# A transformer layer with routed experts: blank rows behind each expert's tokens instead of ahead of them, and the waits for the outputs moved from GpSimd to SyncE

## The diff under test

The blank rows at the head of the regions go, all but those of the end region, and each region begins at its row 0. Once the first 7 groups are counted, SyncE writes 640 blank rows (the last group's 512 and 128 more) from each expert's next free row on, and the last group's scatters wait for that. The second round's tiles are counted forward from where the first round stopped. GpSimd issues outputs without waiting for earlier ones, and SyncE waits for the last 15 at the end.

```diff
+    AFTER = GB * S + P
...
+        tail_i = sb("tail_i", [1, E], I32)
...
-        TABLE_1, TABLE_2 = 14, 27
+        TAILS, TABLE_1, TABLE_2 = 1, 16, 27
...
@@ SyncE, start
             sp.wait_ge(consts, CONSTS)
-            for e in range(E + 1):
-                sp.dma_start(routed[e * REGION:e * REGION + P, :], blank[:]).then_inc(blank_in, 16)
+            sp.dma_start(routed[E * REGION:E * REGION + P, :], blank[:]).then_inc(blank_in, 16)
...
@@ SyncE, before the load of the down weights
+            sp.wait_ge(table, TAILS)
+            for e in range(E):
+                tail = sp.value_load(tail_i[0:1, e:e + 1], min_val=e * REGION, max_val=e * REGION + TOKENS - GB * S)
+                sp.dma_start(routed[bass.ds(tail, AFTER), :].rearrange("(c p) n -> p c n", p=P),
+                             spread(blank[:], 1, AFTER // P)).then_inc(tails_in, 16)
+
             sp.wait_ge(s_ready, 4 * (B - 2))
             sp.dma_start(rt_dn.rearrange("p (k n) -> p k n", n=D),
                          rt_down.rearrange("e (k p) n -> p (e k) n", p=P)).then_inc(wr_in, 16)
...
@@ SyncE, tiles
-            sp.wait_ge(blank_in, 16 * (E + 1))
+            sp.wait_ge(blank_in, 16)
...
+            for j in range(TILES - RING, TILES):
+                sp.wait_ge(out_in[j % RING], 16 * (j // RING + 1))
...
@@ GpSimd, scatters
                 if step.startswith("scatter"):
+                    if g == NG - 1 and step == "scatter 0":
+                        pool.wait_ge(tails_in, 16 * E)
...
-            nc.gpsimd.iota(next_row[:], [[REGION, E]], base=P, **ramp).then_inc(consts, 1)
+            nc.gpsimd.iota(next_row[:], [[REGION, E]], base=0, **ramp).then_inc(consts, 1)
...
-            nc.gpsimd.iota(region[:], [[REGION, E]], base=P, **ramp).then_inc(consts, 1)
+            nc.gpsimd.iota(region[:], [[REGION, E]], base=0, **ramp).then_inc(consts, 1)
...
@@ GpSimd, outputs
-            def written(j):
-                pool.wait_ge(out_in[j % RING], 16 * (j // RING + 1))
-
             def write_out(j):
-
-                if 4 <= j <= ROUND1:
-                    written(j - 4)
-                if j == ROUND1:
-                    for i in range(1, 4):
-                        written(j - 4 + i)
                 pool.wait_ge(y_done, j + 1)
...
-            for j in range(TILES - RING, TILES):
-                pool.wait_ge(out_in[j % RING], 16 * (j // RING + 1))
...
@@ VectorE, tables
-                if tiles == ROUND2:
-
-                    entry(nc.vector.scalar_tensor_tensor(out=first[:, 0:E], in0=ntiles[:], scalar=-float(P),
-                                                         in1=next_row[0:1, :], op0=ALU.mult, op1=ALU.add))
-                    entry(nc.vector.tensor_tensor(stride[:], first[:, 1:], first[:, 0:E], ALU.subtract))
...
             def first_table():
 
+                entry(nc.vector.tensor_copy(tail_i[:], next_row[0:1, :]))
+                assert entries[0] == TAILS
                 nc.vector.tensor_copy(first[:, 0:E], region[:])
...
                 entry(nc.vector.scalar_tensor_tensor(out=first[:, 0:E], in0=cnt[:], scalar=float(P), in1=region[:],
                                                      op0=ALU.mult, op1=ALU.add))
+                entry(nc.vector.tensor_tensor(stride[:], first[:, 1:], first[:, 0:E], ALU.subtract))
                 assert entries[0] == TABLE_1
```

More of the change, by code:

```diff
@@ L282, in decoder_layer @@
         blank_in = sem("blank_rows_written")
+        tails_in = sem("blank_rows_behind_written")
         rec_in = [sem(f"tile_landed_{i}") for i in range(RING)]
```

## The computation

```python
def _L0_ffn_ref(hidden_states, gate_w, sh_gate, sh_up, sh_down, rt_gate, rt_up, rt_down):
    x = hidden_states.reshape(-1, h)
    logits = x @ gate_w
    top_id = jnp.argmax(logits, axis=-1)
    xs = x * jax.nn.sigmoid(jnp.max(logits, axis=-1, keepdims=True))
    g = jnp.einsum('th,ehi->eti', xs, rt_gate)
    u = jnp.einsum('th,ehi->eti', xs, rt_up)
    y = jnp.einsum('eti,eih->eth', jax.nn.silu(g) * u, rt_down)
    routed = jnp.einsum('eth,te->th', y, jax.nn.one_hot(top_id, E, dtype=x.dtype))
    shared = _swiglu(x, sh_gate, sh_up, sh_down)
    return (shared + routed).reshape(b, s, h)

x = x + _L0_attn_ref(_layernorm(x), ...)
x = x + _L0_xattn_ref(_layernorm(x), ctx_768, ...)
x = x + _L0_ffn_ref(_layernorm(x), ...)
```

## Where the time went without the edit

| | |
|---|---|
| time, median of 3 runs | 612.64 us (612.51 to 612.65) |
| time of the profiled execution | 612.87 us |
| its span in the trace | 611.1 us |
| busy: PE, DVE, ACT, POOL | 576.1, 429.8, 432.4, 312.7 us |
| chain that ended last: PE, ACT, DVE, POOL, issue, DMA | 65%, 16%, 10%, 3%, 3%, 1% |
| DMA moved | 23.70 MB, mean 39 GB/s |
| tile loads (`prob<-routed`), to landing | 39 of 128.5 KB, median 2.3 us |
| outputs (`out_dram`), to landing | 39, median 2.3 us |

### Profiler output for the unedited kernel

How to read it: one execution, slowest core, us unless ns; L and a number is a source line. 1 busy time by engine, 2 the same in 40 slices (tenths; PEclk the granted TensorE clock), 3 DMA queues, 4 the chain that set the end, 5 groups by cost and what they waited for, 6 DMA issues and landing times.

```text
span 611.1 us, 15124 instructions
## 1 busy us (share of the span) xinstructions
PE 576.1 (94%) x5467; PEld 528.3 (86%) x5467; DVE 429.8 (70%) x1185; ACT 432.4 (71%) x1514; POOL 312.7 (51%) x331
## 2 busy tenths in 40 slices
PE   7888999999999999999999999999999999899991
PEld 7776999998999899989999899889898988789990
DVE  4868676877685858676876686677766568588771
ACT  2568778687877787677767786768777876666770
POOL 3635562365336743674357524753563437346673
PEclk9899999999999999999999999999999999999996
DMA  7540000100010000000001000000400201332620
GB/s 169 124 68 14 18 2 1 32 2 2 1 32 18 20 2 14 27 29 1 14 19 36 2 15 1 27 10 3 137 30 9 70 3 53 97 109 75 169 84 14
DMA packets 24954, 23.70 MB, mean 39 GB/s; under 512 B 6976, under 2 KB 22464, under 8 KB 24880
## 3 DMA queue, kind: packets, MB, share of 16 engines
q1 hardware_dynamic: 21520, 15.96, 10.0%
q0 software_dynamic: 2784, 6.50, 3.1%
q10 hardware_dynamic: 576, 0.26, 0.3%
HBM read 15.03 MB, written 7.95 MB: 38 GB/s over the span
## 4 chain that ended last, share of the span: by engine, by line
PE 65%; ACT 16%; DVE 10%; POOL 3%; issue 3%; DMA 1%; ACTq 0%; POOLq 0%; DVEq 0%
PE bank L1214 8%; PE bank L1364 8%; PE bank L1332 7%; PE bank L1353 7%; PE bank L1342 7%; PE bank L1216 7%; PE bank L1215 7%; ACT prob L1088 7%; PE bank L1469 4%; PE bank L1221 2%; PE bank L1486 2%; PE bank L1313 2%; ACT probT L1094 2%; ACT L1059 1%; PE bank L1265 1%
## 5 line engine op out<-in xcount | busy, mean ns | idle before, releaser
L1088 ACT ACTIVATE prob<-bank,mneg 128x128 f32<-128x128 f32 x512 | 183.4, 388 | 63.4 <-DVE mneg L857 63.3
L589 POOL TENSOR_TENSOR prob<-prob,rden 128x512 f32<-128x512 f32 x128 | 131.1, 1045 | 104.1 <-DVE rden L864 103.9
L1088 ACT ACTIVATION_READ_ACCUMULATOR prob<-bank,mneg 128x1 f32 x512 | 115.7, 226 | 0.0
L1094 ACT COPY probT<-bank 128x512 f32<-128x512 f32 x128 | 78.0, 609 | 19.3 <-PE bank L1342 18.7
L857 DVE TENSOR_REDUCE mneg<-bank 128x4 f32<-128x512 f32 x128 | 83.1, 670 | 2.5 <-PE bank L1332 2.5
L1342 PE MATMUL bank<-ident,prob 128*128 128x128 f32 x512 | 78.6, 276 | 3.4 <-POOL prob L589 2.0
L528 POOL TENSOR_TENSOR rstd<-var_eps,neg_half 128x4 f32<-128x4 f32 x24 | 24.7, 1030 | 99.1 <-DVE var_eps L691 99.1
L1342 PEld LDWEIGHTS bank<-ident,prob 128*128 128x128 f32 x512 | 59.6, 142 | 10.5 <-ACT probT L1094 3.1
L1332 PE MATMUL bank<-kT,qT 64*128 64x128 f32 x1024 | 66.2, 279 | 0.7 <-ACT prob L1088 0.4
L1332 PEld LDWEIGHTS bank<-kT,qT 64*128 64x128 f32 x1024 | 59.9, 188 | 6.7 <-issue 2.8
L1364 PE MATMUL bank<-xwo,oT 128*128 128x128 f32 x512 | 63.7, 277 | 0.5 <-ACT oT L1098 0.5
(11 more groups left out here) (196 smaller groups left out, 1360.0 us busy)
## 6 DMA issues: line engine op xcount, KB each, us to landing
prob<-routed SPq DMA_DIRECT2D x39, 128.5 KB, 2.3
s_work<-in_x_dram SPq DMA_DIRECT2D x8, 256.0 KB, 2.7
ctx_nat<-in_ctx_dram SPq DMA_DIRECT2D x8, 192.0 KB, 2.6
routed<-blank SPq DMA_DIRECT2D x9, 128.5 KB, 4.3
s_work<-in_L_ffn_rt_gate_dram SPq DMA_DIRECT2D x1, 1024.0 KB, 5.5
s_work<-in_L_ffn_rt_up_dram SPq DMA_DIRECT2D x1, 1024.0 KB, 9.4
out_dram<-probT,prob POOLq DMA_INDIRECT x39, 2.3
prob<-in_L_xattn_Wq_dram SPq DMA_DIRECT2D x1, 512.0 KB, 6.4
```

The costliest lines, as they stand in the source:

```text
L589: nc.gpsimd.tensor_tensor(view, view, spread(rden[:, m % 2, c * NC:(c + 1) * NC], 2, S), ALU.mult)\
L1088: last = nc.scalar.activation(prob[:, m % 2, p * S:(p + 1) * S], score_bank[c][:, i * S:(i + 1) * S], ACT.Exp, bias=mneg[:, m % 2, p:p + 1 ...
L1094: nc.scalar.copy(probT[:, m % 2, c * 512:(c + 1) * 512], made(r1, ("T", m, c))[:])\
```

## Forecast, written ahead of the run

TensorE was taken to pace the routed tiles and GpSimd's output issue to set the end. A 13 us stall less 0.5, minus 3.3 us of gains, made about 9 us slower: 621.5 us, range 614.5 to 629.5 us.

## Timing with the edit

The edit cost 2.3% of the run time.

The changed kernel takes 626.34 us (median of 8 executions, 625.98 to 627.76) against 612.58 us (median of 8, 611.81 to 614.12): a ratio of 1.0226, 95% interval 1.0213 to 1.0239. It is slower by 13.8 us, inside the stated range and on the stated side. The profiled execution took 628.15 us (span 626.4 us), 1.8 us above the median, so differences read between the two traces are about 1.5 us larger than that of the medians. One execution of a later kernel (664.57 us, mean granted clock 0.846 where the others had 0.984 to 0.989) was in a slower state and is left out of that kernel's median.

A forecast was written before the change was run, and what follows sets the result against it.

The forecast's parts named there:

- the stated side: Whole kernel: slower, at chance 0.81, against 0.15 faster and 0.04 within 0.2%.
- The mechanism it named: SyncE's queue: 5.26 MB of blank rows go ahead of the down weights that TensorE awaits, stalling it about 13 us.
- The time of the blank rows: Eight writes on SyncE's queue, 5.26 MB: 20 to 32 us, say 24.5, ending near 536.5 us.
- the term for the restart behind the stall: TensorE after its stall: 0.5 us less, since the output product no longer waits for its input.
- That the queue serves in order: SyncE's queue: down weights, issued behind the blank rows, end 5 us after them, near 541 us.
- the strongest way to the other side: SyncE's queue not in order, weights and first tiles slip past blank rows: no stall, 609.4 us; faster had chance 0.15.
- The stall of TensorE: Ahead of TensorE's first tile: about 13 us waiting for the down weights, less 0.5, filled by nothing.
- The gains: GpSimd's outputs and VectorE's second table: 2.86 us and a rough 0.4 us, together 3.3 us.
- the hold of the 22nd output: GpSimd's idle 3.16 us before that output, usually 0.30: removing it moves later outputs up 2.86 us, all counting.
- The table's part: Two small VectorE steps leave the second table: a rough 0.4 us gained.

## Afterwards

### Why the prediction was right, and where its terms were off

The prediction was that the kernel gets slower by about 9 us, to 621.5 us, with 614.5 to 629.5 us as the range. It took 626.34 us against 612.58 us. The mechanism it named is the one that the runs show: blank rows ahead of TensorE's first data on one queue. The time of the blank rows was too small, the term for the restart behind the stall had the wrong sign, and the gain at the end was missing; part of this cancelled.

**The main cause.** Eight writes of 640 blank rows, 5.26 MB, go into SyncE's queue once VectorE has counted the first seven groups, at 511.7 us, ahead of the expert's down weights and of the first tile, which TensorE needed at 528.2 us. TensorE got its first tile at 544.2 us. With the same eight writes issued at 28.8 us instead, to fixed rows, and the first group's scatters waiting for them instead of the last group's, there was no stall and the kernel took 608.44 us, ratio to the kernel before 0.9935 (0.9915 to 0.9955). So the writes cost about 18 us at their place (1.0226 - 0.9935 of 612.6 us), and the rest of the change gains 4.3 us.

**That the queue serves in order** was the step on which the forecast hung; the strongest way to the other side was that the weights and the first tiles slip past. They did not. With the down weights issued at 479.9 us again and only the tiles behind the blank rows, TensorE still waited 11.7 us for a tile of 128.5 KB, and the kernel took 621.98 us; the tile, issued at 530.6 us, landed at 539.1 us, 0.3 us behind the last blank write. What did slip past was on another queue: in the changed kernel GpSimd's scatter issued at 521.38 us landed after 9.9 us, at 531.3 us, while the blank write issued 1 us before it landed at 535.2 us. It was slowed all the same, from 2.5 us, and the prediction did not count that: the tile loads wait for these scatters. With the weights early this moved the issue of the first tile from 525.7 to 530.6 us; in the changed kernel SyncE, held by the weights' issue until 530.8 us, waited only 0.5 us for them. The Trainium skill, DMA: Bandwidth & Descriptors, section "Queues, rings and completion order", says that a DMA engine takes the descriptors of one issuer's queue in ring order and takes turns between the queues of different issuers; the traces agree, with a tile that landed right behind the blank rows on the same queue and a scatter that landed 3.9 us ahead of an earlier blank write on the other.

**The time of the blank rows** was put at 24.5 us, from 162 and 267 GB/s seen while short blank rows were written, with an end near 536.5 us. They took 28.6 us, from 511.7 to 540.3 us, or 184 GB/s. The rate of the engines was right while they were full (210 to 260 GB/s in the windows from 515 to 540 us), but not all of it went to the blank rows: in the first 4 us the engines moved 193 GB/s at a share of 0.58, and from 511 to 530 us GpSimd's queue moved 0.78 MB, an estimated 3.4 us at 230 GB/s. With 256 rows for each expert, 2.1 MB in as many transfers, the first tile came at 532.9 instead of 544.2 us and the kernel took 616.07 us, which shows that the bytes are the larger part.

**The stall of TensorE** was put at 13 us and was 16.0 us. The blank rows ended 3.8 us later than forecast (540.3 for 536.5 us); the down weights landed 3.4 us behind them, where 5 us had been counted, and TensorE began its first tile 0.5 us behind the weights, which had not been counted.

**The restart behind the stall** is the step that failed: the prediction counted 0.5 us in favour, since the output product would find its input ready. The trace shows 3.8 us against: the first output stands 12.05 us behind the first tile, 8.24 us before. The input was not ready, because in ScalarE's program its copy of the first tile's gate and up weights, which waits for all the routed weights, stands ahead of the copies that the output product needs (at 544.38 and 544.91 us in the trace); TensorE waited 1.46 us for it (0.52 us before). With the down weights early that wait went away, and the first output followed the first tile by 9.58 us. The other part goes with the clock: the granted clock fell from 1.00 to 0.50 (from 2.4 to 1.2 GHz) after TensorE had gone idle near 528 us, and was still 0.50 from 545 to 550 us. The output product took 3.76 us instead of 2.02 us, the first tile's product 1.92 us instead of 1.06 us. The Trainium skill, TensorE: Matmul & The Clock Gate, section "What's actually happening", names 1.2 GHz as the state of an idle TensorE and 2.4 GHz as that of a busy one; the trace agrees. Read from the trace, 0.9 us of the 3.8 are the longer wait for ScalarE, and the other 2.9 us lie in TensorE's slower operations: from the start of the output product to the second tile it takes 3.54 us instead of 1.86 us, and most of the rest falls to the first tile's product. No run confirms this by taking the clock's part away: a filler of matmuls that ended 2 us before the data did not keep the clock up, and one that ran 15 us too long showed 7.43 us at full clock, but with all the data there. That is 0.8 us less than before the change, so the gain that the prediction counted does exist where ScalarE's copies are done.

**The gains** were put at 3.3 us: 2.86 us for the hold of the 22nd output (GpSimd no longer waits for four earlier outputs there), 0.4 us for two VectorE steps that left the second table. The hold's part came out exactly: the 21st output is 19.54 us later than before and the 22nd 16.68 us. The table's part is put at 0.3 us (first output 19.82 us later, 21st 19.54 us); no run tests it alone.

**What was missing** is 1.4 us at the end. From the start of the last output's issue to the end of the span it takes 8.50 us with the last waits on GpSimd and 7.07 us with them on SyncE. With these waits alone put back on GpSimd, the stretch was 8.45 us.

In the traces the sum is 16.0 + 3.8 - 0.3 - 2.9 - 1.4 = 15.2 us, for 15.3 us between the spans. The medians are 13.8 us apart; the profiled execution of the changed kernel was 1.8 us above its median, and which stretch is shorter in the others no trace shows.

### What to carry to other kernels

A write that nothing waits for until much later still holds everything that is issued behind it on the same queue. Before such a transfer goes in, divide its bytes by the rate of full engines (here 5.26 MB at 210 to 260 GB/s, 20 to 25 us), add what other queues move meanwhile, and compare with the moment at which the next load is needed; here 28.6 us stood in front of a load needed in 16.5 us. Transfers on other queues land later too (a scatter after 9.9 us instead of 2.5 us), so look for what waits for them. A stall of the main engine costs more than its length: count the clock behind it, and the in-order engines that come out of it with their work in the wrong order.

### What the runs showed of the hardware that was not expected

- Behind many bytes SyncE is held at the issue itself: 4.66 us for the down weights behind eight writes of 640 rows, 0.87 us behind eight of 256 rows, 0.86 us with nothing in front. The first tile's issue held it for 8.27 us behind the weights, 0.33 us is the usual one.
- The time that SyncE needs to issue eight writes goes with their size more than with the register that holds each address: 14.2 us for 640 rows each, 9.45 us for 256 rows each, 12.4 us for 640 rows each at fixed addresses without a register.
- Waiting for the last outputs on SyncE instead of GpSimd shortened the end by 1.4 us: 7.07 to 7.10 us in six kernels, 8.45 and 8.50 us in two.
- TensorE, kept busy by the filler until 544.3 us, then idle for 2.0 us and again for 1.6 us, had a mean granted clock of 0.67 from 545 to 550 us.
